# Two image blocks through a vision tower: from lockstep to a lead of one attention, with new work lists and new homes of buffers

**Trace summary.** The page is one execution under the profiler, slowest core; times in us unless marked ns, Lnnn a source line. Parts: engine busy times, 40 slices in busy tenths (PEclk is TensorE's granted clock), DMA queues, the critical chain, the costliest instruction groups (busy, mean ns, idle before and its releaser), DMA issues.

```text
span 307.0 us, 6537 instructions
## 1 busy us (share of the span) xinstructions
PE 280.8 (91%) x2618; PEld 252.0 (82%) x2618; DVE 201.0 (65%) x463; ACT 168.1 (55%) x332; POOL 60.3 (20%) x58
## 2 busy tenths in 40 slices
PE   8799998989999999899999999988789799898991
PEld 5797876869778989899998999777577687888891
DVE  2594728785765685855442884647669789566985
ACT  1385866456787265539663870751355648836420
POOL 0352302210923231100000000203132241010601
PEclk9999999997999999899999999999999999999997
DMA  6990430000000160030230411101100000000001
GB/s 218 353 321 1 112 143 1 2 0 2 2 0 2 23 235 3 2 105 0 79 102 2 152 46 62 58 4 29 29 2 0 2 2 0 3 0 2 0 25 35
DMA packets 6925, 16.59 MB, mean 54 GB/s; under 512 B 1164, under 2 KB 3888, under 8 KB 6896
## 3 DMA queue, kind: packets, MB, share of 16 engines
q1 hardware_dynamic: 5840, 15.05, 14.9%
q10 hardware_dynamic: 1056, 1.13, 1.3%
HBM read 15.29 MB, written 0.88 MB: 53 GB/s over the span
## 4 chain that ended last, share of the span: by engine, by line
PE 70%; DVE 11%; ACT 7%; issue 5%; DMA 3%; POOL 2%; ACTq 1%; POOLq 0%; DVEq 0%
PE R L530 6%; PE R L531 6%; PE R L532 6%; PE G L537 6%; PE G L623 5%; PE R L650 4%; PE G L541 4%; PE G L538 4%; PE G L539 4%; PE G L540 4%; PE R L684 4%; DMA cols_sb<-in_cols 3%; ACT hid_tmp L985 3%; POOL rs L1484 2%; PE G L634 2%
## 5 line engine op out<-in xcount | busy, mean ns | idle before, releaser
L985 ACT ACTIVATE hid_tmp<-G,hcols_sb 128x288 f32<-128x288 f32 x84 | 37.1, 493 | 44.5 <-PE G L541 37.9
L530 PE MATMUL R<-w_parts,hid_hi 128*96 128x192 f32 x216 | 54.9, 254 | 0.7 <-DVE hid_lo L1251 0.7
L531 PE MATMUL R<-w_parts,hid_hi 128*96 128x192 f32 x216 | 54.6, 253 | 0.0
L532 PE MATMUL R<-w_parts,hid_lo 128*96 128x192 f32 x216 | 54.4, 252 | 0.0
L1484 POOL TENSOR_TENSOR rs<-shifted_var,mhalf 96x3 f32<-96x3 f32 (+3 forms) x13 | 14.1, 1084 | 156.0 <-DVE shifted_var L1113 155.8
L1251 DVE TENSOR_TENSOR hid_lo<-hid_tmp,hid_hi 128x576 fp32r<-128x576 f32 x33 | 25.0, 768 | 24.5 <-ACT hid_hi L997 24.4
L530 PEld LDWEIGHTS R<-w_parts,hid_hi 128*96 128x96 f32 x216 | 35.1, 162 | 1.4 <-issue 1.3
L531 PEld LDWEIGHTS R<-w_parts,hid_hi 128*96 128x96 f32 x216 | 35.1, 163 | 0.0
L532 PEld LDWEIGHTS R<-w_parts,hid_lo 128*96 128x96 f32 x216 | 35.1, 162 | 0.0
L537 PE MATMUL G<-XT_hi,w_parts 128*128 128x288 f32 x72 | 23.2, 323 | 1.6 <-DVE XT_hi L1182 1.2
L997 ACT ACTIVATE hid_hi<-hid_tmp 128x576 fp32r<-128x576 f32 x33 | 22.6, 685 | 1.1
(11 more groups left out here) (179 smaller groups left out, 701.3 us busy)
## 6 DMA issues: line engine op xcount, KB each, us to landing
raw_w<-in_ew SPq DMA_DIRECT2D x4, 768.0 KB, 4.3
raw_w<-in_ew SPq DMA_DIRECT2D x4, 576.0 KB, 3.7
keys<-in_x SPq DMA_DIRECT2D x3, 288.0 KB, 5.3
keys<-in_x SPq DMA_DIRECT2D x1, 864.0 KB, 10.5
raw_w<-in_mw SPq DMA_DIRECT2D x1, 768.0 KB, 15.1
raw_w<-in_fw SPq DMA_DIRECT2D x1, 768.0 KB, 4.3
brows_sb<-in_brows SPq DMA_DIRECT2D x1, 675.5 KB, 12.6
values<-in_conv_w ACTq DMA_DIRECT2D x2, 288.0 KB, 4.5
```

What stands on the lines that cost most here:

```text
L530: mm(o, w[0], m[0], start=start, stop=False)
L531: mm(o, w[0], m[1], start=False, stop=False)
L532: return mm(o, w[1], m[0], start=False, stop=stop)
L985: out_of(turn, A(tmp[:, u, :], gbanks(turn, 128, BLOCK)[:, u, :], ACT.Gelu, bias=hcols_sb[:, bias, 2 * i + u:2 * i + u + 1]))
```

**Starting point.**

| What | Before |
|---|---|
| median of three runs (lowest, highest) | 310.36 us (309.74, 315.93) |
| profiled execution, own time | 309.03 us |
| profiled execution, span | 307.0 us |
| granted TensorE clock, mean | 0.981 |
| TensorE busy | 280.8 us, 91% of the span |
| VectorE, ScalarE, GpSimd busy | 201.0, 168.1, 60.3 us |
| chain that ended last | TensorE 70%, VectorE 11%, ScalarE 7%, issue 5% |

**Computes.**

```
h = tok(x)                      # 16x16 patches, conv, position embedding
h = ln(h + attn0(h))            # 12 heads, weights (1 + A + A*A/2) / sum
h = ln(h + ffn0(h))             # ln1, softmax attention, MLP 192->768->192, ln2,
                                # then 4 experts 192->768->192, top-2 gates per token
h = ln(h + attn1(h))            # one head of width 192, softmax
h = ln(h + ffn1(h))             # images 0..7: attention and MLP
                                # images 8..15: three branches of heads and channels,
                                # 192, 96 and 64 wide, weighted and summed
```

**Patch.** The block that has the branches becomes block 0, and it leads block 1 by an attention: block 1 goes through its second attention while block 0 is in the MLP and the first experts, and goes through expert E0 last, while block 0 is in the single-head attention. So E0's weights are loaded and split twice (seven rounds in place of six), the gates and their ranks are computed for each block by itself, and ScalarE's list has seven table changes in place of three. Upper parts of weights move from ScalarE to VectorE, one copy for a whole matrix, and lower parts from VectorE to GpSimd. The split qkv weights live in a slot of expert weights in place of the hidden activations. Seven of the "s" pieces write to the turn buffers G in place of R. The narrow branches' second matrix takes three matmuls per step in place of two (one of which had both parts of the weights as its moving operand). TensorE waits for its data before it claims a turn, except at the places in IDLE, and IDLE has 92 matmuls in place of 41. The lists of all engines are new.

```diff
-MHA = {0: 0, 1: 1, 3: 2}
-ROUNDS = ["M", "E0", "E1", "E2", "E3", "F"]
+ROUNDS = [("M", (0, 1), 0), ("E0", (0,), 1), ("E1", (0, 1), 1), ("E2", (0, 1), 0), ("E3", (0, 1), 1), ("E0", (1,), 0), ("F", (0, 1), 0)]
+ROUND_NO = {(name, b): r for r, (name, blocks, _) in enumerate(ROUNDS) for b in blocks}
+for _v in ("V1", "V2"):
+    ROUND_NO[_v, 0] = ROUND_NO["F", 0]
+TURN_OF_EXPERT = [["E0", "E1", "E2", "E3"], ["E1", "E2", "E3", "E0"]]
...
-    ("v", 1, 1, 1), ("S", 1, 1, 0), ("W", 1, 0, 3), ("S", 1, 1, 1), ("S", 1, 1, 2), ("T", 1, 1, 0), ("O", 1, 0),
-    ("S", 1, 1, 3), ("T", 1, 1, 1), ("p", 1, 0), ("W", 1, 1, 0), ("T", 1, 1, 2), ("x", 2, 0), ("W", 1, 1, 1),
-    ("T", 1, 1, 3), ("W", 1, 1, 2), ("h", "M", 0, 0), ("W", 1, 1, 3), ("h", "M", 0, 1), ("O", 1, 1), ("h", "M", 0, 2),
-    ("p", 1, 1), ("x", 2, 1), ("s", "M", 0), ("h", "M", 1, 0), ("h", "M", 1, 1), ("x", 3, 0), ("h", "M", 1, 2),
-    ("h", "E0", 0, 0), ("s", "M", 1), ("h", "E0", 0, 1), ("h", "E0", 0, 2), ("x", 3, 1), ("gate", 0), ("gate", 1),
-    ("h", "E0", 1, 0), ("s", "E0", 0), ("ct",), ("h", "E0", 1, 1), ("h", "E0", 1, 2), ("h", "E1", 0, 0),
-    ("h", "E1", 0, 1), ("h", "E1", 0, 2), ("s", "E0", 1), ("h", "E1", 1, 0), ("h", "E1", 1, 1), ("h", "E1", 1, 2),
...
-    ("S", 3, 1, 0), ("S", 3, 1, 1), ("v", 3, 1, 0), ("S", 3, 1, 2), ("T", 3, 1, 0), ("S", 3, 1, 3), ("T", 3, 1, 1),
-    ("x", 6, 0), ("W", 3, 1, 0), ("T", 3, 1, 2), ("v", 3, 1, 1), ("W", 3, 1, 1), ("T", 3, 1, 3), ("h", "F", 0, 0),
-    ("W", 3, 1, 2), ("h", "F", 0, 1), ("W", 3, 1, 3), ("O", 3, 1), ("h", "F", 0, 2), ("p", 3, 1), ("s", "F", 0),
-    ("x", 6, 1), ("last tile", "F", 0), ("h", "F", 1, 0), ("h", "F", 1, 1), ("h", "F", 1, 2), ("h", "V1", 1, 0),
-    ("h", "V1", 1, 1), ("h", "V1", 1, 2), ("h", "V2", 1, 0), ("s", "F", 1), ("h", "V2", 1, 1), ("h", "V2", 1, 2),
-    ("s", "V1", 1), ("s", "V2", 1),
...
+    ("W", 1, 0, 2), ("W", 1, 0, 3), ("p", 0, 1), ("O", 1, 0), ("p", 1, 0), ("x", 2, 0), ("x", 1, 1), ("h", "M", 0, 0),
+    ("h", "M", 0, 1), ("h", "M", 0, 2), ("k", 1, 1), ("q", 1, 1), ("s", "M", 0), ("vt", 1, 1), ("S", 1, 1, 0),
+    ("S", 1, 1, 1), ("v", 1, 1, 0), ("v", 1, 1, 1), ("T", 1, 1, 0), ("S", 1, 1, 2), ("S", 1, 1, 3), ("T", 1, 1, 1),
+    ("W", 1, 1, 0), ("T", 1, 1, 2), ("W", 1, 1, 1), ("T", 1, 1, 3), ("W", 1, 1, 2), ("x", 3, 0), ("W", 1, 1, 3),
+    ("O", 1, 1), ("gate", 0), ("p", 1, 1), ("h", "E0", 0, 0), ("x", 2, 1), ("h", "E0", 0, 1), ("h", "E0", 0, 2),
+    ("h", "M", 1, 0), ("h", "M", 1, 1), ("h", "M", 1, 2), ("s", "E0", 0), ("h", "E1", 0, 0), ("s", "M", 1), ("ct", 0),
+    ("h", "E1", 0, 1), ("cb", 0), ("h", "E1", 0, 2), ("x", 3, 1), ("h", "E2", 0, 0), ("s", "E1", 0),
...
+    ("x", 4, 0), ("cb", 1), ("h", "E3", 1, 1), ("h", "E3", 1, 2), ("k", 2, 0), ("q", 2, 0), ("s2", 0), ("s", "E3", 1),
+    ("t2", 0), ("h", "E0", 1, 0), ("h", "E0", 1, 1), ("z2", 0), ("h", "E0", 1, 2), ("p", 2, 0), ("s", "E0", 1),
+    ("x", 5, 0), ("k", 3, 0), ("x", 4, 1), ("q", 3, 0), ("q", 2, 1), ("k", 2, 1), ("S", 3, 0, 0), ("S", 3, 0, 1),
+    ("vt", 3, 0), ("s2", 1), ("T", 3, 0, 0), ("S", 3, 0, 2), ("v", 3, 0, 0), ("v", 3, 0, 1), ("S", 3, 0, 3),
+    ("t2", 1), ("T", 3, 0, 1), ("W", 3, 0, 0), ("z2", 1), ("T", 3, 0, 2), ("W", 3, 0, 1), ("T", 3, 0, 3),
+    ("W", 3, 0, 2), ("p", 2, 1), ("W", 3, 0, 3), ("O", 3, 0), ("p", 3, 0), ("x", 5, 1), ("k", 3, 1), ("x", 6, 0),
+    ("q", 3, 1), ("vt", 3, 1), ("v", 3, 1, 0), ("S", 3, 1, 0), ("v", 3, 1, 1), ("S", 3, 1, 1), ("S", 3, 1, 2),
+    ("T", 3, 1, 0), ("S", 3, 1, 3), ("T", 3, 1, 1), ("W", 3, 1, 0), ("T", 3, 1, 2), ("h", "F", 0, 0), ("W", 3, 1, 1),
+    ("h", "F", 0, 1), ("W", 3, 1, 2), ("T", 3, 1, 3), ("h", "F", 0, 2), ("W", 3, 1, 3), ("h", "V1", 0, 0),
+    ("h", "V1", 0, 1), ("O", 3, 1), ("h", "V1", 0, 2), ("p", 3, 1), ("s", "F", 0), ("h", "V2", 0, 0), ("s", "V1", 0),
+    ("x", 6, 1), ("h", "V2", 0, 1), ("h", "V2", 0, 2), ("h", "F", 1, 0), ("h", "F", 1, 1), ("h", "F", 1, 2),
+    ("s", "V2", 0), ("s", "F", 1),
 ]
...
 IDLE = {
-    ("k", 0, 0): 6, ("W", 0, 1, 2): 4, ("q", 1, 0): 2, ("W", 1, 0, 0): 1, ("T", 1, 0, 2): 1, ("x", 2, 1): 4,
-    ("x", 3, 0): 4, ("h", "E0", 0, 0): 3, ("x", 3, 1): 1, ("t2", 0): 1, ("s2", 1): 2, ("W", 3, 0, 1): 1,
-    ("T", 3, 0, 2): 2, ("v", 3, 1, 0): 1, ("T", 3, 1, 2): 2, ("h", "F", 0, 0): 1, ("x", 6, 1): 1,
-    ("h", "V1", 1, 0): 4,
+    ("x", 0, 0): 5, ("k", 0, 0): 4, ("O", 0, 0): 3, ("W", 0, 1, 0): 1, ("T", 1, 0, 2): 1, ("T", 1, 0, 3): 1,
+    ("p", 1, 0): 2, ("x", 2, 0): 4, ("x", 1, 1): 1, ("T", 1, 1, 0): 1, ("T", 1, 1, 2): 1, ("T", 1, 1, 3): 1,
+    ("O", 1, 1): 4, ("x", 2, 1): 3, ("x", 3, 1): 4, ("h", "E2", 0, 0): 3, ("ct", 1): 2, ("s", "E2", 0): 1,
+    ("h", "E3", 0, 1): 1, ("s2", 0): 3, ("p", 2, 0): 2, ("x", 5, 0): 5, ("k", 3, 0): 12, ("O", 3, 0): 3,
+    ("p", 3, 0): 1, ("x", 5, 1): 1, ("k", 3, 1): 14, ("v", 3, 1, 0): 7, ("h", "V2", 0, 1): 1,
 }
+
+
+IN_TURN = [("s", "M", 0), ("s", "E0", 0), ("s", "E1", 0), ("s", "E0", 1), ("s", "F", 0), ("s", "V1", 0), ("s", "V2", 0)]
...
 
-        qkv_parts = {a: [hid[place][part][:, :, :].rearrange("p k t -> p (k t)")[:, 0:2 * 3 * DIM]
-                         .rearrange("p (k n) -> p k n", k=2) for part in range(2)] for a, place in ((0, 1), (1, 0), (3, 0))}
+        wide = 3 * DIM
+        second_slot = [w_both[1][i][:, :, :, :].rearrange("p k u n -> p (k u n)") for i in range(2)]
+        homes = {0: [p[:, :, :].rearrange("p k t -> p (k t)") for p in hid[1]]}
+        for a, i in ((1, 1), (3, 0)):
+            homes[a] = [second_slot[i][:, 0:2 * wide], second_slot[i][:, 2 * wide:4 * wide]]
+        qkv_hi, qkv_lo = [{a: [p[part][:, k * wide:(k + 1) * wide] for k in range(2)] for a, p in homes.items()}
...
-            def qkv_upper(a, half):
-
-                if half == 0:
-                    act.wait_ge(loaded[f"qkv{a}"], 16)
-                    if a == 1:
-                        wait_full(act, ("c", 1))
-                    else:
-                        act.wait_ge(rfull, BTILES * (SECOND_NO["s", "E3", 0] + 1))
-                A(qkv_parts[a][0][:, half, :], qkv_sb[a][:, half, :], ACT.Copy).then_inc(qs_hi, 1)
-
-            def weight_upper(r, i, half):
-
-                if half == 0:
-                    act.wait_ge(raw_loaded[i], 16 * (r + 1))
-                    wait_slot_free(act, r, i)
-                A(halved(w_parts[r % 2][i][0], half), halved(raw[i], half), ACT.Copy).then_inc(ws_hi, 1)
...
-            def weight_lower(r, i, half):
-
-                dve.wait_ge(ws_hi, 2 * CAST_NO["ws", r, i] + half + 1)
-                hi, lo = [halved(p, half) for p in w_parts[r % 2][i]]
-                v.tensor_tensor(lo, halved(raw[i], half), hi.bitcast(F32), ALU.subtract).then_inc(ws_lo, 1)
+            def weight_upper(r, i):
+
+                dve.wait_ge(raw_loaded[i], 16 * (r + 1))
+                wait_slot_free(dve, r, i)
+                v.tensor_copy(w_parts[ROUNDS[r][2]][i][0], raw[i][:]).then_inc(ws_hi, 1)
...
+            def weight_lower(r, i):
+
+                pool.wait_ge(ws_hi, SPLIT_NO["ws", r, i] + 1)
+                hi, lo = w_parts[ROUNDS[r][2]][i]
+                g.tensor_tensor(lo, raw[i][:], hi.bitcast(F32), ALU.subtract).then_inc(ws_lo, 1)
...
-
-                            both = R_slots[0:TILE, at:at + 2 * width].rearrange("p (u c) -> p u c", u=2)
-                            hi, lo = [p[:, k, t * TILE:(t + 1) * TILE] for p in src]
-                            mm(both, hi, w_both[r % 2][1][:, k, :, 0:width], start=(k == 0), stop=False)
-                            last = mm(R_slots[0:TILE, at:at + width], lo, w_parts[r % 2][1][0][:, k, 0:width],
-                                      start=False, stop=(k == HK - 1))
-                            continue
-                        last = mm_split(R_slots[0:TILE, at:at + width], [p[:, k, t * TILE:(t + 1) * TILE] for p in src],
-                                        [p[:, k, 0:width] for p in w_parts[r % 2][1]], k == 0, k == HK - 1)
-                    last.then_inc(rfull, 1)
+                        last = mm_split(o, [p[:, k, t * TILE:(t + 1) * TILE] for p in src],
+                                        [p[:, k, 0:width] for p in w_parts[slot][1]], k == 0, k == HK - 1)
+                    if turn not in IN_TURN:
+                        last.then_inc(rfull, 1)
+                if turn in IN_TURN:
+                    last.then_inc(full, 1)
...
+            def turn_sum(rnd, b):
+
+                turn = ("s", rnd, b)
+                width = WIDTH.get(rnd, DIM)
+                wait_full(dve, turn)
+                if rnd[0] == "E":
+                    wait_expert(rnd, b)
+                    for i in range(BTILES):
+                        out_of(turn, expert_sum(rnd, b, b * BTILES + i, gslots(turn, TILE, BTILES)[:, i, :]))
+                    return
+                if rnd not in WIDTH:
+                    wait_resid(rnd, b)
+                else:
+                    wait_emptied(dve, ("s", "F" if rnd == "V1" else "V1", b))
+                other = Y if rnd in WIDTH else RB
```

(259 more changed lines are left out.)

270 lines of the change are left out of this document (133 added, 137 removed), and 145 rows, old and new, of tables (ORDER, POOL_ORDER, SCALAR_ORDER, VECTOR_ORDER).

**Estimate beforehand.** TensorE was taken as the bound: 272 work + 20 identity matmuls + 3.6 start + 6 end + about 5 waits = 306.6, less about 2: span near 304.5. With 3.4 above span and 2.5 clock gain: 305.4 us, range 296 to 316.

**Effect.** New time over old: 1.029, so slower.

| What | Before | After |
|---|---|---|
| median (lowest, highest) | 310.05 us (309.1, 315.93) | 318.69 us (317.49, 319.88) |
| ratio, 95% interval | | 1.029 (1.023 to 1.034) |
| span of the profiled execution | 307.0 us | 317.1 us |
| TensorE busy; rest of the span | 280.8; 26.2 us | 296.2; 20.9 us |
| VectorE, ScalarE, GpSimd busy | 201.0, 168.1, 60.3 us | 198.1, 156.5, 109.7 us |

A forecast was written before the change was run, and what follows sets the result against it.

The forecast's parts named there:

- 272 us of real work: TensorE's busy time without identity matmuls, real matmuls with their latencies: about 272 us, hardly changed by the change.
- 20 us of identity matmuls: On TensorE: 92 identity matmuls take about 20 us, 11 us more than before.
- some 13 us of idle time: TensorE's idle terms: 3.6 us at the start, 6 at the end, about 5 of waits, less about 2 for latencies.
- 5 us less 2: TensorE's waits left between start and end: about 5 us, less about 2 for latencies no longer before a gap.
- TensorE bounds the kernel: Whole kernel before the change: TensorE is the bound, busy 280.8 of 307.0 us.
- The narrow branches take more instructions over the same columns: Narrow branches on TensorE: more instructions, same columns; no time was added for this.
- GpSimd's long subtractions delay the norms, which might end it at 318: GpSimd's 4 us pieces delay each norm, the 16 us of waits stay: about 318 us; slower by over 2%, 0.16.
- Most of the 16 us of waits close, to about 5: TensorE's mid-kernel waits: block 0's experts fill gaps during block 1's attention, so 16 us fall to about 5.
- 51 more identity matmuls are 11 us: On TensorE: 92 identity matmuls against 41, about 0.22 us each, 11 us more; in gaps they cost nothing new.
- A fuller clock in the last stretch gives back 2.5 us: End of the kernel: the cooler 0.90 clock should rise, worth about 2.5 us.
- The time stands 3.4 us above the span: Whole kernel: the median stood 3.4 us above the profiled span, 310.36 against 307.0 us.
- ScalarE's relief: ScalarE gives up 18 us of weight copies and gains four table loads of 1.28 us.

**Why the prediction was wrong.**

The prediction said 305.4 us, faster by 1.6%, with a range of 296 to 316; the kernel took 318.69.

The main cause of the slower time is two small parts of the change that act beside the lead of block 0. With the narrow branches' second matrix back at two matmuls per step the kernel took 314.96 us, with one of GpSimd's fourteen subtractions moved to VectorE 315.81, with both 311.93 against 318.69: 6.8 us of a loss of about 9. The lead itself, the larger part of the change, then gives nothing measurable (ratio to before 1.004, 0.998 to 1.010).

By its terms, the forecast put 272 us of real work, 20 us of identity matmuls and some 13 us of idle time into the span. In the profile real matmuls ran for 275.7 us, identity matmuls alone for 20.5, and TensorE was idle for 20.9: 4.1 us in the first 20, 5.7 from 299 us on, and 11.1 between. So the work was put 3.7 us too low, and the waits between, for which the forecast had 5 us less 2, some 8 us too low; the start, the end and the identity matmuls came out about as forecast.

- *TensorE bounds the kernel.* Right: it is busy 296.2 of 317.1 us, and the 36 matmuls added in the narrow branches lengthened the time.
- *The narrow branches take more instructions over the same columns*, and the sum had no term for them. This step failed. TensorE's time there goes by the matmul, hardly by the column: 54 matmuls of 96 columns took 4.60 us, 54 of 192 columns 4.89. The 18 added matmuls in each of two branches cost 2.8 us of TensorE's work, and with them gone 3.7 us of the time came back. The Trainium skill, "TensorE: Matmul & The Clock Gate", section "Back-to-back issue gap", says that in a stream of weight loads and matmuls both set the spacing, about 81 ns at 128 columns; the trace agrees, with 85 ns at 96 columns.
- *GpSimd's long subtractions delay the norms, which might end it at 318.* The time came near, but by chance, as the mechanism hardly acted: all inverse deviations on GpSimd but one start about 0.1 us after their variance, and that one 1.4 us, as one did before the change. The subtractions were over-priced too, at 4 us each and 56 in all; they took 3.5 and 2.7 us, 44 us in all (half of them have the 1152 columns that the 2.97 us already stood for). What the step left out is that GpSimd holds up VectorE. One subtraction of VectorE with both inputs in SBUF took 3.96 in place of 0.76 us beside a subtraction of GpSimd, and TensorE waited 2.76 us; with that one GpSimd piece moved, 2.9 us came back. The Trainium skill, "SBUF — State Buffer", section "SBUF: two separate sides", says that VectorE with two SBUF inputs and GpSimd take a shared port pair for a whole instruction each, and the second blocks; the trace agrees, as the VectorE piece ended 0.61 us after GpSimd's. Moving all the expert and MLP subtractions to VectorE was much worse (329.54 us), so with these lists it is the one meeting, not the move as a whole, that costs.
- *Most of the 16 us of waits close, to about 5.* This step failed as well, and it carried the forecast. They fell to 11.1 us only, 2.76 of them the wait just named, while the identity matmuls that stand in gaps took 11.8 us more than before. Counted as delay (what TensorE's pieces take beyond their unhindered length, identity matmuls included), the lead closes gaps in the single-head attention, 7.3 to 2.8 us, where block 1's expert runs beside it. But that expert is also block 1's last, and only then does block 1 start its chain of norm, single head, norm, last attention. It reaches the last attention's norm while block 0 is in its own next norm: there TensorE has 14 identity matmuls and nothing else for 3.4 us, and without any identity matmul it waits 3.52 us at that place for its input. Delay in the last attention grows from 8.2 to 14.6 us, and stays there with the two parts undone. That this is the lead's own cost is read from the trace and not tried apart.
- *51 more identity matmuls are 11 us.* Sized about right (the time in which they ran alone went from 8.7 to 20.5 us) and right that their number tells of gaps that remain; the sum then still put only 5 us of other waits beside them. They are no loss: without all 92 the kernel took 325.43 us.
- *A fuller clock in the last stretch gives back 2.5 us.* This step failed, by a reading: the low clock there came after TensorE's last matmul, which had ended at 300.3 us, so there was nothing to give back. The low clock that did cost time before stood elsewhere, at half from 70.3 to 73.7 and from 128.4 to 131.8 us. Stretches of the profile before (TensorE's busy time is the first figure behind the length, the clock the third from the end):

```profile
70.00:100.00 30.00, 29.25 (x309) 25.20 (x309) 18.70 (x43) 23.01 (x48) 12.46 (x19) 0.94 0.01 2
...
295.00:300.00 5.00, 5.00 (x61) 5.00 (x60) 4.57 (x16) 0.00 (x0) 0.00 (x0) 1.00 0.16 44
300.00:307.00 7.00, 0.26 (x4) 0.15 (x2) 3.24 (x14) 0.00 (x0) 1.25 (x2) 0.67 0.12 32
```

The kernel after had the full clock in the middle and lost as much at the end: half from 302.3 to 309.1 us, from within the 54 matmuls of 64 columns on, while TensorE was never idle; the F piece after them took 7.28 in place of 4.8 us. With 192 columns in their place the clock held there, but a low stretch then stood behind the 2.7 us wait of the experts, and the time was 318.20.

- *The time stands 3.4 us above the span.* This was 1.4 us too much: the 310.36 us were of another execution than the span of 307.0, whose own time was 309.03; after the change it is 318.89 to 317.1.
- *ScalarE's relief.* It came, 168.1 to 156.5 us, with four more table loads, and off the path.

What stays open: with both parts undone the kernel is still likely some 2 us slower than before (spans of 309.4 and 307.0 us), and it ran at full clock up to its last matmul. An estimate from the 6.8 us at half clock before is that this alone should have given it up to 3.4 us; the trace shows the longer waits of the last attention against it, but no run takes them away. Why the clock fell at one place and not at another is not shown, and whether other lists for the last attention would make the lead pay was not tried.
